# Two transposed-score products placed earlier in TensorE's order, in a kernel of feed-forward, attention and feed-forward

### What is the reference?

```python
x = x + 0.5 * ffn(layernorm(x), gate, up, down)      # x: 8 x 256 x 256, f32
x = x + attention(layernorm(x), Wqkv, b_qkv, Wout, b_out)
x = x + 0.5 * ffn(layernorm(x), gate, up, down)

# ffn: 4-bit weights with block scales, 256 -> 2048 -> 256
gate = xt @ Wg.T; up = xt @ Wu.T
out = (gelu_tanh(gate) * up) @ Wd.T
# attention: 16 heads of 16, sequence 256, batch 8
scores = q @ k.T / 4 + alibi_bias        # the bias depends on the key alone
scores = where(causal, scores, -1e9)
out = (softmax(scores) @ v) @ Wout.T + b_out
```

### What does the change do?

Only TensorE's order in a quarter of a step changes. The transposed scores of the quarter's first pair move from behind the two value products to directly behind the second up product, ahead also of the transpose for the next tile's first half. Those of the second pair move from the end of the quarter to directly behind the down product, ahead of the projection of the keys (quarter 0), the transposed maxima (quarters 1 and 3), the output projection (quarter 2) and the transpose for the next tile's second half.

```diff
@@ -1138,6 +1138,8 @@
                     if u == 1 and batch(c + 2):
                         transpose_att(c + 2)
                     up(f, n0 + 1)
+                    if batch(c):
+                        scores_t(c, 2 * u, maxed)
                     if odd and u == 3 and f + 1 < 2 * TILES:
                         pe.wait_ge(gelu_done, NT * (f + 1))
                         transpose_y(f + 1, 0, GATE)
@@ -1145,10 +1147,10 @@
                     if batch(k):
                         values(k, q)
                         values(k, q + 1)
-                    if batch(c):
-                        scores_t(c, 2 * u, maxed)
                     if f > 0 or n0 > 0:
                         down(f, n0 - 1 if f == 0 else n0)
+                    if batch(c):
+                        scores_t(c, 2 * u + 1, maxed)
                     if u == 0 and batch(c + 1):
                         qk_project(c + 1, 1)
                     if u == 1 and batch(c):
@@ -1160,8 +1162,6 @@
                     if odd and u == 3 and f + 1 < 2 * TILES:
                         pe.wait_ge(lo_done, NT * (f + 1))
                         transpose_y(f + 1, 1, UP)
-                    if batch(c):
-                        scores_t(c, 2 * u + 1, maxed)
                     if odd and u == 3:
                         if f == 0:
                             down(f, NT - 2)
```

### Where does the old version spend its time?

The page is one execution under the profiler, slowest core; times in us unless marked ns, Lnnn a source line. Parts: engine busy times, 40 slices in busy tenths (PEclk is TensorE's granted clock), DMA queues, the critical chain, the costliest instruction groups (busy, mean ns, idle before and its releaser), DMA issues.

```text
span 688.6 us, 13309 instructions
## 1 busy us (share of the span) xinstructions
PE 658.9 (96%) x5040; PEld 434.9 (63%) x5040; DVE 482.6 (70%) x955; ACT 424.9 (62%) x640; POOL 186.5 (27%) x170
## 2 busy tenths in 40 slices
PE   6879899999999999999999999999999999999997
PEld 2445456666667677677677676776666756565654
DVE  7989854578867888877888778887676544454333
ACT  2645533343887877977877887877878743333332
POOL 3545300020243433324423424423334210000000
PEclk9999999999999999999999999999999999999999
DMA  3553000333303302304205106016000000000000
GB/s 103 187 186 109 1 10 1 47 46 48 47 3 48 48 1 49 47 1 65 30 2 75 21 15 79 4 30 91 7 2 3 1 32 1 1 0 31 1 1 31
DMA packets 25320, 25.87 MB, mean 38 GB/s; under 512 B 2602, under 2 KB 23466, under 8 KB 25258
## 3 DMA queue, kind: packets, MB, share of 16 engines
q1 hardware_dynamic: 24578, 24.44, 19.2%
q10 hardware_dynamic: 680, 0.59, 0.3%
HBM read 10.00 MB, written 2.10 MB: 18 GB/s over the span
## 4 chain that ended last, share of the span: by engine, by line
PE 75%; DVE 13%; ACT 5%; issue 4%; DMA 1%; POOL 1%; DVEq 0%; ACTq 0%
PE ps L896 41%; PE ps L959 6%; PE ps L962 6%; PE ps L961 6%; PE ps L1080 3%; DVE ps L703 3%; DVE il L712 2%; ACT ih L466 2%; PE ps L1057 2%; PE ps L1062 2%; DVE yn L673 2%; PE ps L1021 2%; PE ps L1103 2%; PE ps L1002 1%; ACT L458 1%
## 5 line engine op out<-in xcount | busy, mean ns | idle before, releaser
L896 PE MATMUL ps<-yT,WU 128*128 128x512 f16 x762 | 185.4, 379 | 6.8 <-DVE il L712 4.6
L896 PE MATMUL ps<-yT,WG 128*128 128x512 f16 x762 | 185.6, 379 | 0.4 <-DVE yT L622 0.4
L404 POOL TENSOR_TENSOR Pl<-Pf,Ph 128x768 f16<-128x768 f32 x64 | 106.1, 1661 | 217.3 <-ACT Ph L512 217.3
L703 DVE SCALAR_TENSOR_TENSOR ps<-ps,w_down,T 128x512 f32<-128x512 f32 x120 | 90.6, 755 | 84.3 <-PE ps L896 79.5
L458 ACT ACTIVATE T<-ps,w_down 128x512 f32<-128x512 f32 x120 | 82.4, 687 | 91.1 <-PE ps L896 90.3
L959 PE MATMUL ps<-WD,ih 128*128 128x256 f16 x480 | 131.5, 274 | 4.5 <-POOL WD L382 3.5
L962 PE MATMUL ps<-WD,il 128*128 128x256 f16 x480 | 131.4, 274 | 0.0
L961 PE MATMUL ps<-WD,ih 128*128 128x256 f16 x480 | 131.4, 274 | 0.0
L896 PEld LDWEIGHTS ps<-yT,WU 128*128 128x128 f16 x762 | 71.9, 98 | 91.1 <-DVE il L712 7.9
L466 ACT ACTIVATE ih<-ps 128x512 f16<-128x512 f32 x120 | 71.4, 595 | 91.9 <-DVE ps L703 91.6
L712 DVE SCALAR_TENSOR_TENSOR il<-ih,ps 128x512 f16<-128x512 f16 x120 | 82.2, 685 | 61.5 <-ACT ih L466 61.3
(11 more groups left out here) (140 smaller groups left out, 870.2 us busy)
## 6 DMA issues: line engine op xcount, KB each, us to landing
QS<-HL SPq DMA_DIRECT2D x48, 128.0 KB, 4.5
KS<-HL SPq DMA_DIRECT2D x48, 128.0 KB, 4.6
out<-X SPq DMA_DIRECT2D x8, 256.0 KB, 2.6
X<-in_x SPq DMA_DIRECT2D x1, 1536.0 KB, 7.0
wqs<-in_wqkv SPq DMA_DIRECT2D x1, 768.0 KB, 4.3
X<-in_x ACTq DMA_DIRECT2D x2, 256.0 KB, 3.2
pk<-in_gate_pk SPq DMA_DIRECT2D x4, 128.0 KB, 3.1
sc<-in_gate_sc SPq DMA_DIRECT2D x4, 128.0 KB, 2.6
```

The costliest lines, as they stand in the source:

```text
L404: pool.tensor_tensor(Pl[:, p % 2], Pf[:, p % 2], Ph[:, p % 2], ALU.subtract).then_inc(pl_done, 1)
L703: dve.scalar_tensor_tensor(out=up, in0=up, scalar=w_down[:, 1:2], in1=ring((T, Tx), N), op0=ALU.mult, op1=ALU.mult).then_inc(inter_done, 1)
L896: mm = pe.matmul(out, w[:, a, kt, col], b(kt), start=(kt == 0 and j == 0), stop=(kt == KT - 1 and j == 2))
```

### How fast was the old version?

| | |
|---|---|
| time, median of 3 runs | 689.76 us (688.65 to 691.59) |
| the profiled execution | 690.75 us, its span 688.6 us |
| TensorE busy | 658.9 us, 96% of the span |
| VectorE busy | 482.6 us, 70% |
| ScalarE busy | 424.9 us, 62% |
| GpSimd busy | 186.5 us, 27% |
| chain that ended last | TensorE 75%, VectorE 13%, ScalarE 5% |

### Did it help?

The edit cost 0.85% of the run time.

| | before | changed |
|---|---|---|
| time, median | 690.13 us (688.65 to 691.59, 4 runs) | 696.05 us (695.0 to 696.6, 4 runs) |
| ratio to before | 1 | 1.0085, 95% interval 1.0067 to 1.0103 |
| span of the profiled execution | 688.6 us | 694.8 us |

The change costs 5.9 us, 0.85%. The prediction was 697.5 us, between 691 and 704 us.

A forecast was written before the change was run, and what follows sets the result against it. The prediction took TensorE as the limit, so that only waits count. It summed 7.5 + 3.5 - 3 = 8 us, from 689.8 to 697.8 us, and predicted 697.5 us, between 691 and 704 us.

The forecast's parts named there:

- Step 1: Middle of the kernel: TensorE is the limit, busy 357.09 of 360 us; no work is removed, so only waits count.
- Step 2: First pair's transposed scores, without value products ahead, wait 0.3 to 0.6 us for the maxima: 7.5 us in all.
- Step 3: Quarter 0: a later key projection delays the second pair's exponential 0.5 us and TensorE waits; seven times, 3.5 us.
- Step 4: Shorter waits ahead of the transposed maxima and a sooner exponential in quarter 2 return some 3 us.
- The other side of the forecast: Maxima waits partly coincide with later waits for exponentials, ScalarE being free sooner: 687 us; no chance of its own given.

### Why was the prediction right, and where a step missed?

The changed kernel took 696.05 us against 690.13 us (ratio 1.0085, interval 1.0067 to 1.0103). The forecast was slower, 697.5 us. It added up two new waits of TensorE, 7.5 and 3.5 us, less 3 us that would come back.

**The main cause.** TensorE waits more and does nothing else differently. Two waits make the net cost. The transposed scores of a quarter's first pair, now directly behind the up product, wait for VectorE's maxima: the waits ahead of all transposed scores go from 0.96 to 5.54 us. The first scores of quarter 1 wait 0.64 us instead of 0.09 us in seven steps, because the key projection ahead of them ends 0.56 us later and ScalarE's sequence hangs on it; all waits ahead of scores go from 1.54 to 6.03 us. With only the second pair's transposed scores of quarter 0 put back behind the key projection the changed kernel took 692.40 us. With only VectorE's maxima taken ahead of one addition in quarter 0 it took 693.29 us. With both, 690.03 us, which can't be told from the kernel before (ratio 1.0003, interval 0.9994 to 1.0012). In that kernel smaller waits of the change remain, and the waits that it took away pay for them; 0.6 us of the gain is of a wait in step 0 that the kernel before has too.

**Step 1: TensorE is the limit, so only waits count.** Right. Busy time between 180 and 540 us fell by 3.7 us of 360 us, at the same granted clock (1.00). The Trainium skill, in Perfetto Trace Analysis, section Identifying the Most-Contended Engine, calls matmul busy time a bad measure of how near a kernel is to its limit. The trace agrees: the whole kernel's matmul busy time rose from 658.9 to 661.8 us while it got slower, its share of the span stayed at 96 and 95%, and the weight loads' idle time showed the waits.

**Step 2: the value products covered the maxima; without them TensorE waits, 7.5 us in all.** The mechanism was right and its size too large. The waits ahead of the transposed scores grew by 4.6 us: 0.55 to 0.66 us in quarter 0 of only three steps, 0.24 to 0.30 us in quarter 1 of seven, about 0.25 us in quarter 2 of four, and none in quarter 3 (step 0's 0.71 us was there before). I had multiplied two quarters' waits, of 0.3 to 0.6 us, by three quarters of every step. But quarter 0 of an even step is the worst case: TensorE has no down product between the projection of the values and the second scores there, while an odd step has one, 1.3 us long, and no wait, with the same work on VectorE. For that quarter itself the estimate was too small: 0.40 us by the modelled end of the up product, and 0.66 us measured. The six matmuls start 0.216 us apart, so the next could start after 1.30 us and not 1.46 us, and 0.09 us passed between the maxima's end and its start.

**Step 3: the second pair's exponential slips by 0.5 us in seven quarters 0, 3.5 us in all.** The wait ahead of quarter 1's first scores was 0.55 us longer each time, and all waits ahead of scores together 4.5 us; those of quarter 2, 0.21 us instead of mostly 0.09 us, the sum left out. But the reason given for it, that the exponential stands behind the copies in ScalarE's order, was only half of it. With the exponential put ahead of the copies in ScalarE's order the scores lost their wait and the kernel still took 695.68 us, because the copy, the table load, the GELU and the f16 low part behind the late projection then held the second up product. What costs is that the projection is late. The Trainium skill states, in PSUM — Partial Sum Buffer, section Engine vs sequencer instructions, that ScalarE's queue is strictly first in, first out. The trace agrees: ScalarE sat idle for 1.84 us ahead of the copy although the second pair's transposed scores had ended, by their modelled end, at 275.76 us, 1.5 us before it; their exponential stood behind that copy.

**Step 4: 3 us come back.** 4.6 us came back, and in other places. No row stood behind the 3 us. The prediction named the transposed maxima, which gave 0.3 us, and a sooner exponential in quarter 2, where the scores behind it had no wait to shorten. What shrank were the waits ahead of the next tile's transposes (3.2 us) and the up products (1.1 us), both for the f16 low part: TensorE now came later to them. One cost was missed, too: at tile boundaries the transposed scores used to stand between the last transposes and the next gate product, and now 0.36 us of waiting shows there four times; the gate products wait 1.8 us more. With only the second pair's call moved they do so as well (1.82 us), with only the first's they don't, and the kernel before has the same 0.36 us at two boundaries without attention.

So the measured sum is 4.6 + 4.5 + 1.8 - 4.6 = 6.3 us for a difference of 6.2 us between the two traces, where the prediction had 7.5 + 3.5 - 3 = 8 us. The total came out closer than its terms: 2.9 us too much in the first and 1.6 us too little in what comes back were partly offset by 1.0 us too little in the second and 1.8 us of a term left out. So the direction was reasoned, and how near the total came is in part luck.

**The other side of the forecast: that the new waits share their time with old ones.** They do, in part. With only the first pair's call moved the kernel was 0.23% slower, with only the second's 0.25%, and with both 0.85%. Each move alone is paid back largely from the same waits, those for the f16 low part, and these can be spent once: three waits of 0.79 us ahead of the next tile's transposes fall to 0.38 and 0.24 us with one move and are gone with both. It wasn't enough to make the kernel faster.

### What carries over to other kernels?

When an in-order engine that limits the kernel has a call moved forward past independent work, ask for every wait of that call how long its releaser had been done in the old place: the work passed over was its cover. Then ask who was waiting for the work that is now behind it, and follow that engine's whole sequence, since reordering that engine only moved the wait to the next product. And don't take the cost of a change for the sum of what its parts cost alone: waits elsewhere can absorb the first microseconds, and only once.

### What was not expected of the hardware and its records?

The profile can put a wait down as "issue" though it hangs on another engine's work. In the changed kernel, of the 12.0 us that the weight loads of the transposed scores stood idle with a cause named, the profile gives 4.8 us to the maxima and 7.2 us to "issue"; taking the maxima ahead of one addition of 0.68 us removed 2.4 us of the "issue" part (7.2 to 4.8 us) and left the other as it was.
